# TensorE's filling products placed anew in a small two-layer Perceiver kernel on eight cores

## The edit

`keep_warm` takes a width. The prologue gets 11 fillings in place of 9 at its start and one ahead of each of the last two steps before the eight. Two more go ahead of the turned input of the first self attention (`a_hT`), two ahead of the centred input `f_hT`, and two more ahead of `x_hT`. The filling inside the three centred inputs is 256 columns wide in place of 512.

```diff
--- before.py
+++ after.py
@@ -711,14 +711,17 @@
                 mm(o, xl[:, i, :], ph, False, False)
                 mm(o, xh[:, i, :], ph, False, stop).then_inc(mx_full if i == CT else s_pv, 1)
 
-            def keep_warm(n):
+            def keep_warm(n, columns=512):
 
                 for _ in range(n):
-                    mm(ps_o[:, :], warm[:, 0:P], warm[:, :])
+                    mm(ps_o[:, 0:columns], warm[:, 0:P], warm[:, 0:columns])
 
             pe.wait_ge(c_pool, 1)
-            keep_warm(9)
-            for step in LATENT_STEPS[:6]:
+            keep_warm(11)
+            for step in LATENT_STEPS[:4]:
+                mx_step(step)
+            for step in LATENT_STEPS[4:6]:
+                keep_warm(1)
                 mx_step(step)
             keep_warm(8)
             mx_step(LATENT_STEPS[6])
@@ -789,7 +792,7 @@
                 tl = start(name)
                 pe.wait_ge(read[added], 1)
                 mm(tl[:, 0:R], row, ident[0:R, 0:R], True, False)
-                keep_warm(1)
+                keep_warm(1, 256)
                 pe.wait_ge(ln_mean, DEFERRED.index(which) + 1)
                 full(mm(tl[:, 0:R], lmv[0:R, 0:1].to_broadcast([R, P]), negident[:, :], False, True))
 
@@ -797,7 +800,7 @@
             turn(0, 1)
             keep_warm(1)
             turn(1, 2)
-            keep_warm(3)
+            keep_warm(5)
             pe.wait_ge(h_ready, 1)
             full(pe.transpose(start("a_hT")[:, 0:P], h, ident))
             keep_warm(2)
@@ -840,6 +843,7 @@
 
 
             pe.wait_ge(c_stack, 1)
+            keep_warm(2)
             centred_turn("f_hT", own, "a_proj", LN_F)
             keep_warm(1)
             pe.wait_ge(read["f_hT"], 1)
@@ -875,7 +879,7 @@
             full(last)
 
 
-            keep_warm(1)
+            keep_warm(3)
             centred_turn("x_hT", own, "f_y", LN_C)
             keep_warm(1)
             pe.wait_ge(read["x_hT"], 1)
```

## The program it belongs to

```python
x = x + _L0_xattn_ref(ctx_1024, _layernorm(x, axis=-1), mask, ...)  # 16 heads of 64 over 2048 + 128 keys
x = x + _L0_attn_ref(_layernorm(x, axis=-1), ...)    # causal, softplus squared, 16 heads of 8
x = x + _L0_ffn_ref(_layernorm(x, axis=-1), ...)     # 8 experts, top 2, SwiGLU, and a shared one
x = x + _L1_xattn_ref(_layernorm(x, axis=-1), ctx_1024)
x = x + _L1_attn_ref(_layernorm(x, axis=-1), ...)    # encoder block with position bias
x = x + _L1_ffn_ref(_layernorm(x, axis=-1), ...)     # 8 experts, top 1, ternary weights
```

## Baseline

| | before |
|---|---|
| time, median of 3 | 221.74 us |
| profiled execution, own time | 219.87 us |
| its span, slowest core (core 2) | 218.0 us |
| spans of the other seven | 216.6 to 217.0 us |
| TensorE busy, core 2 | 202.9 us (93%) |
| share of the chain that ended last | TensorE 77%, VectorE 8%, ScalarE 5%, GpSimd 4% |
| filling products, core 2 | 61 in the records, shortest 377 ns |
| granted TensorE clock of core 2, 8 to 10 us and 10 to 12 us | 0.50 and 0.66 |
| the same of the other seven cores | 1.00 and 1.00 |

### Its profile

The page is one execution under the profiler, slowest core; times in us unless marked ns, Lnnn a source line. Parts: engine busy times, 40 slices in busy tenths (PEclk is TensorE's granted clock), DMA queues, the critical chain, the costliest instruction groups (busy, mean ns, idle before and its releaser), DMA issues.

```text
span 218.0 us, 3906 instructions; the slowest of 8 cores (216.6 to 218.0 us)
## 1 busy us (share of the span) xinstructions
PE 202.9 (93%) x1317; PEld 152.7 (70%) x1325; DVE 166.4 (76%) x444; ACT 146.1 (67%) x276; POOL 67.5 (31%) x91
## 2 busy tenths in 40 slices
PE   6799988999999999999999999999889889888994
PEld 2367667688778888787888788888654556575593
DVE  2688959658899789899799899898664647775554
ACT  3538647986779879999789799697715554263230
POOL 4152993399840266420456400000010200000200
PEclk9799999999999999999999999999999999999999
DMA  5999935000000000000093000000120000000000
GB/s 78 304 254 205 279 143 192 5 2 0 0 3 0 2 0 3 2 0 0 9 307 95 0 2 3 2 0 0 29 82 0 3 2 0 3 0 3 0 0 6
DMA packets 7090, 10.99 MB, mean 50 GB/s; under 512 B 768, under 2 KB 4512, under 8 KB 6944
## 3 DMA queue, kind: packets, MB, share of 16 engines
q1 hardware_dynamic: 6640, 10.38, 17.0%
q10 hardware_dynamic: 432, 0.38, 0.7%
HBM read 10.72 MB, written 0.03 MB: 49 GB/s over the span
## 4 chain that ended last, share of the span: by engine, by line
PE 77%; DVE 8%; ACT 5%; issue 4%; POOL 4%; DMA 2%; POOLq 0%; ACTq 0%; DVEq 0%
PE ps_s L521 24%; PE ps_o L521 23%; PE mx L521 21%; PE setup L521 6%; DMA cols<-in_cols 2%; POOL probl L447 1%; ACT wvo L1048 1%; PE setup L572 1%; ACT prob L1100 1%; DVE probl L447 1%; ACT probh L1106 1%; POOL lrs L1802 1%; ACT arena L1224 0%; DVE w2q L1296 0%; DVE junk L1383 0%
## 5 line engine op out<-in xcount | busy, mean ns | idle before, releaser
L1100 ACT ACTIVATE prob<-ps_s,maskb 128x512 f32<-128x512 f32 x68 | 46.9, 690 | 6.3 <-PE ps_s L521 4.6
L1106 ACT CAST probh<-prob 128x512 fp32r<-128x512 f32 x68 | 42.2, 620 | 10.2 <-PE ps_o L521 8.1
L1383 DVE CUSTOM_DVE_ANT_0 junk<-mx,maskrow 128x512 bf16<-128x512 f32 x64 | 41.8, 688 | 7.9 <-PE mx L521 7.8
L447 POOL TENSOR_TENSOR probl<-prob,probh 128x512 fp32r<-128x512 f32 x25 | 32.6, 1310 | 22.8 <-ACT probh L1106 22.8
L447 DVE TENSOR_TENSOR probl<-prob,probh 128x512 fp32r<-128x512 f32 x43 | 31.1, 727 | 3.5 <-ACT probh L1106 3.0
L521 PE MATMUL ps_s<-Ql,xTh 128*128 128x512 f32 x68 | 27.4, 403 | 0.6 <-ACT prob L1100 0.4
L521 PE MATMUL mx<-xTh,Qh 128*128 128x512 f32 (+1 forms) x80 | 26.4, 391 | 0.6 <-DVE mxs L1383 0.4
L521 PE MATMUL ps_s<-Qh,xTl 128*128 128x512 f32 x68 | 26.8, 394 | 0.0
L521 PE MATMUL ps_s<-Qh,xTh 128*128 128x512 f32 x68 | 26.8, 394 | 0.0
L521 PE MATMUL ps_o<-probl,xh 128*128 128x512 f32 x64 | 26.1, 409 | 0.6 <-POOL probl L447 0.4
L521 PE MATMUL ps_o<-probh,xl 128*128 128x512 f32 x64 | 25.1, 393 | 0.0
(11 more groups left out here) (344 smaller groups left out, 350.3 us busy)
## 6 DMA issues: line engine op xcount, KB each, us to landing
w2q<-in_w SPq DMA_DIRECT2D x1, 1152.0 KB, 13.4
xf<-in_ctx SPq DMA_DIRECT2D x2, 512.0 KB, 8.1
xf<-in_ctxT SPq DMA_DIRECT2D x1, 1024.0 KB, 5.4
wkT<-in_ctx SPq DMA_DIRECT2D x1, 1024.0 KB, 7.1
wsq<-in_squares SPq DMA_DIRECT2D x1, 652.0 KB, 11.2
prob<-in_swiglu_out SPq DMA_DIRECT2D x1, 576.0 KB, 4.3
arena<-in_Wkv SPq DMA_DIRECT2D x1, 512.0 KB, 11.1
arena<-in_Wout SPq DMA_DIRECT2D x1, 512.0 KB, 12.4
```

What stands on the lines that cost most here:

```text
L447: eng.tensor_tensor(probl[:, n % 3, :], prob[:, n % 3, :], probh[:, n % 3, :].bitcast(F32), ALU.subtract).then_inc(s_pl[low_engine(n)], 1)
L1100: act.activation(prob[:, n % 3, :], ps_s[n % 2][:, :], ACT.Exp, bias=maskb[:, i:i + 1]).then_inc(s_exp, 1)
L1106: act.copy(probh[:, n % 3, :], prob[:, n % 3, :]).then_inc(s_ph, 1)
L1383: mx_done(dve.tensor_tensor_reduce(junk[:, MX_NUMBER[step] % MXB, :], mx[:, :], maskrow[:, 512 * c:512 * c + 512], 1.0, -3.0e38, ALU.add, ...
```

## Expected

TensorE was taken to bound the kernel where the change acts. From 221.74 us, 0.3 us for the halved fillings and 0.6 us for the weighed clock loss came off, giving 220.8 us, range 219.6 to 222.1.

## Timing with the edit

Faster: a run takes 1.3% less time than it did.

| | time, median | executions | ratio to before, 95% interval |
|---|---|---|---|
| before | 221.58 us (220.53 to 222.16) | 4 | |
| after | 218.59 us (218.31 to 219.17) | 4 | 0.9874 [0.9831, 0.9916] |

Faster by 3.0 us in this pair.

What follows compares the result with a forecast made beforehand.

Steps and rivals of the forecast that it cites:

- the new fillings fit into time in which TensorE waited: Prologue and tail gaps: one more filling costs about 0.21 us at full clock and fits into TensorE's idle time.
- TensorE's low clock in the prologue: Slowest core, 8 to 10 us: granted clock 0.50; fillings that keep the clock up bring back 1.4 us.
- the clock's term: Prologue: 1.4 us back if a core fell in most timed runs, weighed a little under a half, 0.6 us.
- the tail's new fillings: Tail, ahead of one turned and two centred inputs: two more fillings in each gap, free at full clock.
- The half width: Inside the three centred inputs: half the filling's width gives back 0.1 us each, 0.3 us in sum, held certain.
- The other side that was named: Short-wait tail: halved filling lets a core fall to 1.2 GHz, losing 1.4 us, about 223.1 us; chance of slower 0.15.

Runs made afterwards that it cites:

- the tail's part alone: Against the kernel before: the tail's six new fillings and the three of half width, prologue as before; 219.54 us, ratio 0.9967 [0.9931, 1.0004].

## Review

### Why the prediction was wrong

The main cause: in the kernel before, single cores fell to the 1.2 GHz level for some 3.4 us, in the prologue and also in the tail, and in most executions the slowest core was one of them; the new fillings took these stretches of low clock away. In 46 executions of the kernel before 63 of 368 cores had such a stretch, ten of them two. With the change 0 of 128 cores had one. A core without a stretch had a median span of 216.6 us, with one 218.3 and with two 219.65. The device time, set by the slowest of eight, was 219.26 us where that core had none (14 executions), 220.26 where it had one (22), and 221.64 where it had two (10).

- Right: the new fillings fit into time in which TensorE waited. The eight old fillings in the prologue started at 8.45 us, against 8.41 before, and the wait ahead of the first self attention's turned input shrank from 0.63 to 0.19 us with nothing behind it later.
- Right: TensorE's low clock in the prologue was a loss that the fillings take away. With the prologue's four new fillings alone 3 of 80 cores still had a stretch, against 45 of 224 beside it, and the kernel took 219.33 us against 220.20.
- The step that failed: the clock's term. The prediction took it as one stretch, in the prologue, worth 1.4 us, and weighed it at a little under a half, which put it at 0.6 us; the tail's new fillings it called free and gave no gain. Measured, the slowest core had a stretch in 32 of 46 executions, and the stretches cost 1.0 us of device time on average over all 46 (their mean, 220.29 us, less 219.26). So it is the weight that was too low. The 1.4 us came out right by luck: where the slowest core had one stretch the time was 1.0 us longer, where it had two 2.4 us, and over the 32 executions these average 1.4.
- The place was missed too. The profile of before had full clock on all cores in the tail while TensorE worked, but it was one execution, and such a stretch comes in some executions only. With only two more fillings at the very start and the tail as before, two cores of the profiled execution fell at about 161 us behind a wait of 0.62 or 0.63 us, their granted clock 0.50 for 3 us. With the tail's part alone and the prologue as before, the kernel took 219.54 us and still had 8 of 80 cores with a stretch. So there were stretches in both places, perhaps more of them in the prologue (8 of 80 left where it isn't filled, 3 of 80 where the tail isn't). The hint was there: the timed runs were 1.9 us above the profiled execution. The prediction saw it and did not follow it to its end.
- The half width (the filling inside the three centred inputs at 256 columns in place of 512) was forecast at 0.3 us. It was 0.32 us by the trace of core 7 and 0.3 us by the median span of the cores. By the device times the whole change took 218.62 us with it and 219.12 with these three fillings at 512 columns, neither with a core at a low clock; the means of these two sets of 12 are 0.4 us apart, so 0.3 us is not contradicted.
- The other side that was named was that the half width lets the clock fall in the tail. With the half width alone every one of ten executions had a core at a low clock, 24 of 80 cores, and the kernel took 220.34 us, no faster than before (1.0031 [0.9994, 1.0069]). That it makes such stretches more frequent than the 45 of 224 of before is likely, not settled. With the other new fillings beside it no core fell.
- The size: much of the 3.0 us belongs to the four executions of before in the first comparison, and not to the change, for after took 218.59 us then and 218.62 later. The median of those four was 221.58 us, where 18 later ones had 220.03 and 28 on a second chip 220.20; it is close to the 221.64 us of a slowest core with two stretches, but the clocks of these four are not on record, so that they had more stretches is an inference. Against the 18, with 12 executions of after, the ratio was 0.9942, about 1.3 us, not far from the 0.9 us that was forecast. Those 1.3 us are about what the stretches (1.0 us on average) and the half width (0.3 to 0.5 us) add up to. From 219.26 us (before, no stretch on the slowest core) to 218.62 is 0.6 us, most of it the width.

The Trainium skill, "TensorE: Matmul & The Clock Gate", section "What's actually happening", says that the array's clock takes one of two levels, set by how busy TensorE has been recently. The runs agree on the levels: the granted clock is 1.00 or 0.50, and values between the two come from windows that a change falls into. On what sets them they agree in part: more work in the waits left 0 of 128 cores with a stretch, but of the cores that waited the same 0.62 us some fell and others did not.

What stays open: why one core falls and its neighbour with the same waits does not; why the four executions of before in the first comparison were slower than the later ones; and which of the two tail places (ahead of the first self attention, or around the centred inputs) was worth more. Only the tail's part as a whole was run.

### What to carry to other kernels

Where the slowest of many cores sets the time, one profile is one draw: look at the mean granted clock of every core in several executions, and when timed runs lie well above the profiled one, ask for stretches of low clock in places that the profile shows at full speed. A short wait of TensorE in a chain of small products can cost more than its length: here the core lost 1.7 us where the clock fell behind 0.62 us of waiting. A filling product placed ahead of the wait cost nothing to speak of here, since it ended before the wait did. A filling that stands on the path itself does cost, 0.1 us per 256 columns here, and could be made smaller without a core falling once the gaps around it were filled.

### What the runs showed of the hardware

- The low clock comes in pieces of nearly the same size: of the 63 cores of the kernel before that had any, 61 had a mean granted clock of 0.984, 0.991 or 0.992. On core 2 of the run with two more fillings at the start it lasted from about 161.0 to 164.5 us, while TensorE was busy again nearly all along.
- It can begin when TensorE is fully busy by the records: on one core it fell at about 170.2 us, with small products, fillings and one wait of 0.54 us in the 2 us before.
- Behind a stretch the tail stays late: that core 2 ended at 218.3 us, and core 0 of the same execution, without a stretch, at 216.7, so nothing behind it took the 1.6 us back.
